# Expert weights in four rings of their own depth, two of them filled from ScalarE's DMA queue

## The diff under test

The pieces get rings of their own depth: four gate slots, three up slots, three down slots, and two slots that each hold the rest rows of two pairs (`DEPTH = (4, 3, 3, 2)`). The rest weights are laid out by two pairs, so that 16 transfers of 768 KB, with 8 KB to a partition, take the place of 32 of 384 KB with 4 KB to a partition. Memory for the fourth gate slot and the second rest slot comes from tiles that are laid over each other (the gate weights of the router, the logits, `row_f`, `w_now` and others move). SyncE keeps the gate and up pieces; a gate now waits for the up piece of two pairs earlier to have landed, an up for the gate piece of the pair before. Gate piece 3 and the second rest piece go out before the expert part starts, once the slot lists and the scores are written. ScalarE sends for the down piece of pair p + 3 itself, on its own queue, right behind its copy of pair p's result, and on odd pairs for the rest of the pairs p + 3 and p + 4. ScalarE's loop over the rounds of pairs is written out.

```diff
@@ -97,26 +97,17 @@
         assert 2 * SLOT_GU >= TILES * HID
         H = h_mem[0:TILE, 0:TILES * HID].rearrange("p (t n) -> p t n", t=TILES)
         X2T = sb("X2T", [P, KH, TOK])
-        logits = sb("logits", [TILE, TILES, E])
         ident = sb("ident", [P, P])
 
         FULL = I // P
         GU = 2 * KH * I
-        WD = 2 * len(IC) * HID
-
-        def slot_of(gate, up, down, rest):
-
-            return gate, up, down, rest
-
-        def ring_slot(t):
-            d = 2 * FULL * HID
-            return slot_of(t[:, WD:WD + GU], t[:, WD + GU:WD + 2 * GU], t[:, 0:d], t[:, d:WD])
-
-        RING = 2 * GU + WD
-        ring0 = sb("ring0", [P, RING])
+        DOWN, REST = 2 * FULL * HID, 4 * HID
+
+        ring = sb("ring", [P, 2 * DOWN + REST + 4 * GU])
+        ring_gu = ring[:, 2 * DOWN + REST:2 * DOWN + REST + 4 * GU].rearrange("p (a n) -> p a n", a=4)
 
         WORDS = KI * HID + 4 * KH * HID
-        wmem = sb("wmem", [P, WORDS])
+        wmem = sb("wmem", [P, WORDS + KH * E + TILES * E])
         wt = wmem[:, 0:KI * HID].rearrange("p (c n) -> p c n", c=KI)
 
         def attn_w(i):
...
@@ -172,27 +163,29 @@
         chosen = carve(0, TOP * E // 2).bitcast(F16).rearrange("p (k e) -> p k e", k=TOP)
         placed = carve(0, TOP * E).rearrange("p (k e) -> p k e", k=TOP)
         x2 = carve(0, HID).rearrange("p (c q) -> p c q", c=KH)
-        zeros = ring1[:, RING - 2 * HID:RING]
-
-        s_x = carve(2, KH * TILE).rearrange("p (c q) -> p c q", c=KH)
+        zeros = ring_gu[:, 3, 0:2 * HID]
+
+        s_x = sb("s_x", [P, KH, TILE])[:, :, :]
         s_a = carve(2, SI).rearrange("p (a n) -> p a n", a=2)
         s_hT = carve(2, 2 * len(HC) * TILE).rearrange("p (c q) -> p c q", q=TILE)
         s_y = carve(2, HID)
+        ys = [carve(2, HID)]
         assert work_words[2] <= KI * TILE + IN + HID
         work_words[2] = KI * TILE + IN + HID
         xgT = [carve(2, KH * P).rearrange("p (c q) -> p c q", c=KH) for _ in range(2)]
         act = [carve(2, I) for _ in range(2)]
         hT = [carve(2, len(IC) * P).rearrange("p (c q) -> p c q", c=len(IC)) for _ in range(2)]
-        ys = [carve(2, HID) for _ in range(ROUND)]
+        ys += [carve(2, HID) for _ in range(ROUND - 1)]
         xg = [carve(2, ROW) for _ in range(ROUND)]
-
-
-        wo_at = KI * HID + 3 * KH * HID
-        sw_end = KH * SI
-        assert 2 * FULL * HID <= KH * HID and sw_end + 2 * HID <= KI * HID
-        third = slot_of(h_mem[:, 0:GU], h_mem[:, GU:2 * GU], wmem[:, wo_at:wo_at + 2 * FULL * HID],
-                        wmem[:, sw_end:sw_end + 2 * HID])
-        wslot = [ring_slot(ring0), ring_slot(ring1), third]
+        fourth_gate = carve(2, GU)
+
+        assert KI * HID + 2 * KH * HID <= sw_end <= sw_end + DOWN + REST <= WORDS + KH * E + TILES * E
+
+        DEPTH = (4, 3, 3, 2)
+        w_slot = [[ring_gu[:, 0], ring_gu[:, 2], h_mem[:, 0:GU], fourth_gate],
+                  [ring_gu[:, 1], ring_gu[:, 3], h_mem[:, GU:2 * GU]],
+                  [ring[:, 0:DOWN], ring[:, DOWN:2 * DOWN], wmem[:, sw_end:sw_end + DOWN]],
+                  [ring[:, 2 * DOWN:2 * DOWN + REST], wmem[:, sw_end + DOWN:sw_end + DOWN + REST]]]
 
 
         gam = sb("gam", [P, D])
...
@@ -306,8 +300,7 @@
         h_out = sem("h_out")
 
         PIECES = 4
-        SLOTS = 3
-        w_in = [[sem(f"w_in{i}_{k}") for k in range(PIECES)] for i in range(3)]
+        w_in = [[sem(f"w_in{i}_{k}") for i in range(DEPTH[k])] for k in range(PIECES)]
         xg_in = [sem(f"xg_in{i}") for i in range(ROUND)]
         w_cp = sem("w_cp")
         xg_tp = sem("xg_tp", 2)
...
@@ -346,23 +339,20 @@
         gamma_row = gamma.rearrange("(a d) -> a d", a=1)
         beta_row = beta.rearrange("(a d) -> a d", a=1)
 
-        def piece(sp, i, k, pair):
-
+        def piece(sp, k, n):
+
+            to = w_slot[k][n % DEPTH[k]]
             if k < 2:
-                of = (w_gate, w_up)[k][2 * pair:2 * pair + 2].rearrange("e (p c) i -> p e (c i)", p=P)
-                to = wslot[i][k].rearrange("p (e n) -> p e n", e=2)
+                of = (w_gate, w_up)[k][2 * n:2 * n + 2].rearrange("e (p c) i -> p e (c i)", p=P)
+                to = to.rearrange("p (e n) -> p e n", e=2)
             else:
-                n = P if k == 2 else I - FULL * P
-                of, to = (w_down, w_rest)[k - 2][pair * n:pair * n + n, :], wslot[i][k][0:n]
-            sp.dma_start(to, of).then_inc(w_in[i][k], 16)
-
-        def load_pair(sp, i, pair):
-            for k in range(PIECES):
-                piece(sp, i, k, pair)
-
-        def landed(eng, k, pair):
-
-            eng.wait_ge(w_in[pair % SLOTS][k], 16 * (pair // SLOTS) + 16)
+                rows = P if k == 2 else I - FULL * P
+                of, to = (w_down, w_rest)[k - 2][n * rows:n * rows + rows, :], to[0:rows]
+            sp.dma_start(to, of).then_inc(w_in[k][n % DEPTH[k]], 16)
+
+        def landed(eng, k, n):
+
+            eng.wait_ge(w_in[k][n % DEPTH[k]], 16 * (n // DEPTH[k]) + 16)
 
         def heads(v):
             return v[0:TILE, :].rearrange("p (h d) -> p h d", d=D)
...
@@ -414,7 +404,8 @@
             sp.dma_start(xin[0:TILE], tile_rows(x, 3, KI)).then_inc(x_in, 16)
             sp.dma_start(wo, wo_t.rearrange("(c p) n -> p c n", p=P)).then_inc(w_o_in, 16)
             sp.dma_start(gt[:, :, :], gate_t.rearrange("(p c) n -> p c n", p=P)).then_inc(w_o_in, 16)
-            load_pair(sp, 0, 0)
+            for k in range(PIECES):
+                piece(sp, k, 0)
 
             def dense_turn(t, columns, rows):
                 if columns:
...
@@ -433,17 +424,17 @@
             dense_turn(0, True, True)
             sp.wait_ge(zero_out, ZEROED)
             done(sp, h_mm, 1)
-            load_pair(sp, 1, 1)
+            for k in range(3):
+                piece(sp, k, 1)
             with sp.Fori(1, TILES - 4) as t:
                 dense_turn(t, True, True)
             dense_turn(TILES - 4, True, False)
 
             done(sp, h_mm, TILES - 1)
             sp.dma_start(swg, sw_gate.rearrange("(p c) n -> p c n", p=P)).then_inc(sw_in, 16)
-            piece(sp, 2, 3, 2)
             dense_turn(TILES - 3, False, False)
             sp.wait_ge(h_out, 16 * (TILES - 2))
-            piece(sp, 2, 0, 2)
+            piece(sp, 0, 2)
             done(sp, qkv_mm, 3 * TILES - 1)
             sp.dma_start(swu, sw_up.rearrange("(p c) n -> p c n", p=P)).then_inc(sw_in, 16)
             for h in range(2):
...
@@ -453,37 +444,35 @@
                 sp.dma_start(swd[0:SH - n * P, c + n, :], sw_down[a + n * P:a + SH, :]).then_inc(sw_in, 16)
             dense_turn(TILES - 2, False, False)
             done(sp, o_mm, TILES - 1)
-            piece(sp, 2, 2, 2)
+            piece(sp, 2, 2)
             dense_turn(TILES - 1, False, False)
             sp.wait_ge(h_out, 16 * TILES)
-            piece(sp, 2, 1, 2)
+            piece(sp, 1, 2)
             sp.wait_ge(sc, 3)
             sp.dma_start(table[0:TOK, HID:ROW].rearrange("(t p) e -> p t e", p=TILE), logits[:, :, :])\
                 .then_inc(score_out, 16)
-            def gate_and_up(pair):
-                done(sp, g_mm, pair - SLOTS)
-                if pair > SLOTS:
-                    landed(sp, 1, pair - 1)
-                piece(sp, pair % SLOTS, 0, pair)
-                done(sp, u_mm, pair - SLOTS)
-                if pair > SLOTS + 1:
-                    landed(sp, 2, pair - 2)
-                piece(sp, pair % SLOTS, 1, pair)
-
-            def down(pair):
-                done(sp, y_mm, pair - SLOTS)
-                if pair > SLOTS:
-                    landed(sp, 3, pair - 1)
-                piece(sp, pair % SLOTS, 2, pair)
-                if pair + 1 < EPAIRS:
-                    landed(sp, 0, pair + 1)
-                piece(sp, pair % SLOTS, 3, pair)
-
-            gate_and_up(SLOTS)
-            for pair in range(SLOTS + 1, EPAIRS):
-                gate_and_up(pair)
-                down(pair - 1)
-            down(EPAIRS - 1)
+
+            def gate(pair):
+                done(sp, g_mm, pair - DEPTH[0])
+                if pair > DEPTH[0]:
+                    landed(sp, 1, pair - 2)
+                piece(sp, 0, pair)
+
+            def up(pair):
+                done(sp, u_mm, pair - DEPTH[1])
+                if pair > DEPTH[1]:
+                    landed(sp, 0, pair - 1)
+                piece(sp, 1, pair)
+
+            done(sp, idx_mm, TILES - 1)
+            sp.wait_ge(x2_out, 16 * TILES)
+            piece(sp, 0, 3)
+            sp.wait_ge(score_out, 16)
+            piece(sp, 3, 1)
+            for done_pairs in range(EPAIRS - 3):
+                if done_pairs + 4 < EPAIRS:
+                    gate(done_pairs + 4)
+                up(done_pairs + 3)
 
             sp.wait_ge(merged, 16)
 
...
@@ -783,15 +772,22 @@
                 reusable(act_, added_all, pair, ROUND)
                 nc.scalar.copy(ys[q], bank[4][:, :]).then_inc(y_ev, 1)
 
+            def weights_behind(pair):
+                if pair + 3 < EPAIRS:
```

(50 more changed lines are left out.)

## The program it belongs to

```python
x = layer_norm(x, g1, b1); x = x @ W + b; h = layer_norm(x, g2, b2)
h = h + attention(_layernorm(h))          # q, k, v, (q k)^2 causal in 15, o @ Wo.T
x = _layernorm(h)                          # then the expert layer
scores = softmax(x @ gate_w.T); topk_w, topk_i = top_k(scores, 6)
buf = zeros((64, 65, 512)).at[flat_i, slot].set(x[token_ids])   # up to 64 tokens an expert
g = einsum('ech,ehi->eci', buf, w_gate)
u = einsum('ech,ehi->eci', buf, w_up)
y = einsum('eci,eih->ech', silu(g) * u, w_down)
out = sum over the 6 of y[expert, slot] * topk_w
shared = silu(x @ sw_gate) * (x @ sw_up) @ sw_down
return h + out + shared
```

## The kernel as it stood

| what | value |
|---|---|
| time, median of 3 runs | 750.13 us (748.99 to 753.73) |
| profiled execution: its own time, its span | 748.62 us, 746.9 us |
| PE busy | 646.3 us (87%) |
| DVE, ACT, POOL busy | 272.0, 156.8, 139.6 us |
| moved by DMA | 186.64 MB, mean 250 GB/s |
| share of the hardware queues (q1), of the software queue (q0) | 60.3%, 13.6% |
| chain that ended last | DMA 49%, PE 32%, DVE 9% |

### One profiled run, no edit

One profiled execution on the slowest core, in us unless ns is written; L12 is line 12 of the kernel. 1 busy time (PEld: TensorE's weight loads), 2 busy tenths in 40 slices (PEclk: granted clock), 3 DMA queues, 4 the chain that ended last, 5 costly groups with the idle time before them and its releaser, 6 DMA issues.

```text
span 746.9 us, 9834 instructions
## 1 busy us (share of the span) xinstructions
PE 646.3 (87%) x3508; PEld 314.9 (42%) x3508; DVE 272.0 (36%) x666; ACT 156.8 (21%) x312; POOL 139.6 (19%) x129
## 2 busy tenths in 40 slices
PE   5897999999998777999999999999978988987640
PEld 1334555445454443444554545444433534433210
DVE  1896487888887585111121111111201201100100
ACT  1022423422422422121112121221111111111000
POOL 1022202202202202021121221221211212211010
PEclk9999999999998798999999999999999999999965
DMA  9991362121032524799999999999998999999846
GB/s 275 275 376 57 111 215 67 30 64 39 26 111 91 182 84 143 255 394 372 352 370 343 367 357 332 373 366 344 351 377 307 333 374 339 327 376 343 285 105 105
DMA packets 45048, 186.64 MB, mean 250 GB/s; under 512 B 5547, under 2 KB 5675, under 8 KB 40275
## 3 DMA queue, kind: packets, MB, share of 16 engines
q1 hardware_dynamic: 35043, 161.99, 60.3%
q0 software_dynamic: 9968, 24.14, 13.6%
HBM read 169.20 MB, written 18.87 MB: 252 GB/s over the span
## 4 chain that ended last, share of the span: by engine, by line
DMA 49%; PE 32%; DVE 9%; issue 4%; ACT 2%; SPq 1%; POOL 1%; DVEq 0%; POOLq 0%; ACTq 0%
PE bank L1217 14%; DMA ring<-in_w_down 13%; DMA ring<-in_w_rest 12%; DMA ring<-in_w_up 11%; DMA ring<-in_w_gate 10%; PE bank L1484 4%; PE bank L1351 3%; PE bank L1231 3%; PE bank L1506 3%; DMA bet<-in_beta 2%; PE bank L1212 1%; PE bank L1367 1%; DVE work L1000 1%; DVE work L903 1%; PE bank L1316 1%
## 5 line engine op out<-in xcount | busy, mean ns | idle before, releaser
L1484 PE MATMUL bank<-ring,work 128*64 128x352 f32 x704 | 114.1, 474 | 17.5 <-DMA ring<-in_w_up 10.6
L1217 PE MATMUL bank<-wmem,work 128*120 128x512 f32 x256 | 117.7, 616 | 3.8 <-DVE work L906 3.0
L573 POOL DMA_INDIRECT out<-work,list_out x32 | 51.1, 1597 | 282.5 <-ACT work L784 131.6
L1175 DVE COPY work<-bank 128x256 f32<-128x256 f32 x32 | 13.6, 424 | 241.2 <-PE bank L1492 241.2
L1484 PEld LDWEIGHTS bank<-ring,work 128*64 128x64 f32 x704 | 52.5, 140 | 81.3 <-issue 56.0
L1351 PE MATMUL bank<-wmem,work 128*120 128x352 f32 x256 | 82.1, 474 | 0.0
L1217 PEld LDWEIGHTS bank<-wmem,work 128*120 128x120 f32 x256 | 47.3, 190 | 64.8 <-issue 60.8
L1506 PE MATMUL bank<-ring,work 128*64 128x512 f32 (+1 forms) x264 | 64.1, 621 | 9.6 <-DMA ring<-in_w_rest 7.2
L532 POOL TENSOR_TENSOR work<-work,seen 120x480 f32<-120x480 f32 x32 | 37.8, 1213 | 173.9 <-ACT work L665 173.9
L1351 PEld LDWEIGHTS bank<-wmem,work 128*120 128x120 f32 x256 | 47.0, 189 | 26.9 <-issue 3.0
L1484 PE MATMUL bank<-H,work 128*64 128x352 f32 x320 | 51.5, 472 | 6.2 <-DMA H<-in_w_up 3.9
(11 more groups left out here) (136 smaller groups left out, 644.9 us busy)
## 6 DMA issues: line engine op xcount, KB each, us to landing
ring<-in_w_gate SPq DMA_DIRECT2D x22, 1408.0 KB, 9.5
ring<-in_w_up SPq DMA_DIRECT2D x22, 1408.0 KB, 10.1
ring<-in_w_down SPq DMA_DIRECT2D x22, 1024.0 KB, 12.2
H<-in_w_gate SPq DMA_DIRECT2D x10, 1408.0 KB, 9.7
H<-in_w_up SPq DMA_DIRECT2D x10, 1408.0 KB, 10.2
wmem<-in_w_down SPq DMA_DIRECT2D x10, 1024.0 KB, 12.1
ring<-in_w_rest SPq DMA_DIRECT2D x22, 384.0 KB, 9.9
work<-in_x SPq DMA_DIRECT2D x8, 480.0 KB, 8.5
```

What stands on the lines that cost most here:

```text
L573: nc.gpsimd.indirect_dma_start(out=out, out_offset=bass.IndirectOffsetOnAxis(ap=list_out[:, q:q + 1], axis=0), in_=ys[q], in_offset=None, ...
L1217: ins = pe.matmul(b[0:TILE, 0:cols], of[:, c, :], w[:, c, :], start=(c == 0), stop=(c == n - 1))
L1484: ins = pe.matmul(bank[b][CAP * h:CAP * h + CAP, 0:I], xgT[i][:, c, CAP * h:CAP * h + CAP], w[:, h, c, :], start=(c == 0), stop=(c == KH - 1))
```

## Timing with the edit

The kernel now needs 4.4% more time.

| kernel | median | against the kernel before, 95% interval |
|---|---|---|
| before | 752.39 us (746.15 to 755.4) | |
| after the change | 785.59 us (780.21 to 789.53) | 1.0444 (1.0406 to 1.0482), slower |

The medians are over all executions, the ratios leave out the few in a slower state (in the last experiment, for one, two of ten, which took 762.46 and 763.3 us). The profiled execution of the changed kernel took 777.87 us, less than any of the ten behind the median; its span is 776.1 us. The bytes are the same (186.65 MB against 186.64), TensorE's busy time nearly so (649.5 us against 646.3).

What follows compares the result with a forecast made beforehand. The prediction took transfers to bound the kernel from about 302 to 716 us; start 5 less 2, end 5 less 4, and rest packets 3 summed to 7 us gained, so 743 us, 8 times in 10 between 730 and 756.

Steps and rivals of the forecast that it cites:

- I hold it for unlikely, since the down piece ... should fill the gap.: Each pair: SyncE's queue drains, half of 28 restarts cost 34 us, total 777 us; slower by over 1% given 0.16.
- The start, 5 us gained less 2 for the collision.: Expert part's start: 1.83 MB sent at about 290 us saves 5 us; colliding with the first gathers costs 2 us.
- The end without idle engines, 5 us.: Last 20 us: of about 7 us unused DMA time, 5 us come back with down sent from ScalarE.
- A last piece with more work behind it, 4 us.: End: the last piece becomes an up piece, with matmuls, transposes and down matmuls behind it; 4 us lost.
- Larger rest pieces, 3 us.: Over the whole stage: fewer, larger rest packets save an estimated 3 us.

Runs made afterwards that it cites:

- the last experiment: The changed kernel with one piece kept open in SyncE's queue, and gate piece 3 and the second rest piece sent behind the first gathers: 754.48 us, 1.0042.

## Review

### Why the prediction was wrong

The prediction was 743 us, faster; 785.59 us were measured, 1.0444 times the kernel before.

**The cause.** SyncE's queue runs empty once in each pair, and in about half of the pairs ScalarE's queue is empty too, so that the DMA engines stand idle. In the change a gate piece waits for the up piece two pairs back to have landed, and with down and rest gone to ScalarE's queue this is the last piece that SyncE has sent. Until the landing has been seen and new pieces have been sent and begun, SyncE's queue holds nothing: around the landing at 408.9 us the DMA share fell to 0.13 and 0.07, and the rate to 29 GB/s. Call a hole a stretch with a share under 0.5 in a slice of one us, and its loss what is missing to 1.00: from 340 to 700 us there were eleven of them at 24 landings, 21 us in all, against two and 3 us in the kernel before, and the rate was 331 GB/s against 353. Experiments show it from both sides. The kernel before, given nothing but one wait that lets its queue run empty, took 781.69 us (1.0448), with 14 holes, 32 us in all. The changed kernel, its waits naming other pieces so that one stays open, took 757.94 us (1.0155) at 354 GB/s with one hole, and with no such waits 754.69 us (1.0069) at 359 GB/s.

The Trainium skill (DMA: Bandwidth & Descriptors, "Anatomy of one DMA — SWDGE (gpsimd) path") puts the fixed part of one GpSimd-issued transfer at about 2 us, most of it between the last byte and the semaphore's update. The pieces here go another way, from SyncE, and the trace shows the same size: from about 407 us, when the bytes had all but stopped, to 408.97 us, when SyncE went on.

**Point by point.**

- *"I hold it for unlikely, since the down piece ... should fill the gap."* This is the step that failed. The prediction had named the mechanism, priced it at 2.4 us a time and 34 us in all, 777 us, and then dropped it on an argument about timing: that a down piece leaves some 7 us behind each up piece's landing and is still under way at the next. In the trace, after the landings at 389.65, 408.97, 424.44 and 439.20 us, the next down piece left 7.4, 12.7, 11.3 and 9.2 us later. A down piece landed some 8 us after it was sent (8.3 in the median), while the up pieces took 14.9 and 13.4 us in the median and up to 20.8; at 407 us both queues were empty. ScalarE sends behind TensorE's down products, so a wait of TensorE for an up piece delays the down piece too: after a wait of 4.5 us that ended at 609.37 us, the next down piece left at 622.05 us, after a hole that began at 618 us. The price that was dropped was near: half of 28 restarts at 2.4 us, 34 us, against eleven holes of 1.9 us in the mean, 21 us, from 340 to 700 us (the waits are 27 in the whole stage). That 777 us lies near the measured 785.59 is in part luck, as the end cost 14 us more than the sum had for it (below) and the 3 us for larger rest pieces are not seen.
- *The start, 5 us gained less 2 for the collision.* TensorE's wait for the first gather grew from 3.2 to 8.7 us, 5.5 us and not 2, and the first refill left at 306.00 us instead of 302.35. In the changed kernel the early sends give as much as they take: with them put behind the first gathers it took 784.62 us, the same.
- *The end without idle engines, 5 us.* It came, and was larger: 700 to 720 us ran at 373 GB/s against 194, 3.6 MB or 10 us. It carried bytes that the stage had failed to carry. The last weights of the chain landed at 727.05 us, 11 us later than before (715.9), and the rates add up to about that: 22 us lost from 340 to 700, 3 lost from 302 to 340, 10 regained at the end and 5 sent early.
- *A last piece with more work behind it, 4 us.* It was 18. When the up piece of pair 30 landed, the up product of pair 30, both products of pair 31 and the down products of pairs 29, 30 and 31 were still to do, and two scatters in a row instead of one: 49 us from the landing to the end of the span, against 31. With the 11 us above, that is the 29 us between the spans of the two profiled executions; the medians are 33 us apart. It is the price of a late last piece: with one piece kept open the last up piece left by 691.5 us instead of about 710, and TensorE waited for none of the weights.
- *Larger rest pieces, 3 us.* No run changes this size alone, and none shows a gain that would be owed to it: with one piece kept open the rate was 354 GB/s with pieces of 768 KB, in the kernel before 353 with those of 384 KB. Nor did moving sends to another sequencer bring rate there. The Trainium skill (DMA: Bandwidth & Descriptors, "Queues, rings and completion order") says that SyncE's and ScalarE's queues are rings on the same 16 DMA engines, which take turns between them; the trace agrees with that: with one piece kept open, down pieces, with only rest pieces beside them in their queue, landed sooner than in the kernel before (9.9 us in the median against 12.2), up pieces later (11.7 against 10.1 into two of the three slots, 14.5 against 10.2 into the third), and the rate was the same.

**Where the hoped-for gain is when the hole is closed.** With one piece open TensorE waited for no weights at all, where before it had waited 31.5 us, and yet the kernel was no faster. It waited 31.6 us for gathered rows instead, in five waits of up to 10.7 us. The gathers landed in 10.6 us in the median against 8.7, and in GpSimd's order each stands behind a scatter; GpSimd's waits for scatters to land were 191 us in all against 106. The next limit lay just behind the weights, so better fed weight slots gave nothing here. Whether the gathers' own latency or the scatters ahead of them set this limit was not tried.

The granted clock was 0.95 in the mean from 340 to 700 us against 0.99: it fell to 0.51, near the lower level of 1.2 GHz, between 455 and 460 us, when TensorE came out of a wait of 7.1 us for an up piece. So it goes with the waits, and it is small beside them: TensorE's busy time in the whole execution grew by 3 us (649.5 against 646.3).

### What to carry to other kernels

A wait that paces transfers should not name the last piece sent on its queue, and what stays open behind the named piece must be large enough: here 1.4 and 1.8 MB were, 1.0 MB was not always. When pieces move to another queue, read again what each remaining pacing wait still leaves open: a gate piece waited for the last up piece in both kernels, which left a down and a rest piece open before and nothing after. Do not count on a second queue to cover the gap unless something ties its sends to it; and before adding weight slots, look at what would end TensorE's waits next, here the gathers.

### What the runs showed of the hardware that was not expected

- An empty queue costs up to 3.5 us at a time, though its transfers are 1.4 MB each, and costs little when another queue still has work: in the changed kernel, at 24 landings from 340 to 700 us, there were eleven holes of 0.8 to 3.1 us. In the kernel before with one wait added, which has one queue for the weights, there were 14 holes of 1.1 to 3.5 us.
- How much lies behind the awaited piece matters. With all pieces on SyncE's queue, six of the twelve landings with 1.0 MB behind them had a hole, and none of those with 1.8 MB.
- Two weight pieces (2.2 MB) sent 2 us ahead of a small gather made TensorE's wait for its rows 8.7 us instead of 3.2. In the other three traces with these early sends it was 7.9 to 8.3 us, and in the other three without them 3.2.
- Pieces unpaced (359 GB/s) and pieces with one open (354 GB/s) both kept the share at 1.01 to 1.02: one open piece of 1.4 MB, with the second queue beside it, was enough to keep the DMA engines full.
